# First four column tiles as plain fp32 products, loaded and weighted in half rows

## The chip, the cores and the metric

One Trainium2 chip, all eight of its cores, one program on each. Core c computes rows 1024c to 1024c+1023 of the result from its own copies of the inputs; the cores do not talk to each other. The metric is the device time of the slowest core in microseconds, as the median of several runs.

## The reference

A graph attention layer with a residual and a layer norm, on 8192 nodes with 256 features:

```
Wh = X @ W.T
s_i = Wh @ r[:256]; s_j = Wh @ r[256:]
e = s_i[:, None] + s_j[None, :]
e = where(e >= 0, e, 0.2 * e); e = where(A == 0, -inf, e)
out = gelu(softmax(e, axis=1) @ Wh)          # exact gelu
y = layernorm(x + out)                       # eps 1e-5
```

`x` is 8192x256 fp32, `A` 8192x8192 int32, `W` 256x256, `r` 512x1.

## The kernel before

Per core the attention is a product of a 1024x8192 weight matrix with an 8192x258 matrix (256 features, the softmax denominator, one column of padding). The 8192 neighbours are 64 **tiles** of 128 (index k), four tiles to a **group** (index g). The core's own 1024 rows are the first two groups. exp(leaky_relu(s_i + s_j)) is split so that no exponential is taken per edge: with R from s_i, X from s_j and V = exp(0.2 s_j), an edge's weight is max(R, X) times a gate from the adjacency matrix, and V scales the features.

The work on a tile:

- SyncE loads its 128x1024 slice of the transposed adjacency (`adj_in`, 512 KB, eight slots) and, by group, 512 KB of `x` (the own two groups into `x_res`, the others into `x_in`).
- ScalarE turns it into `gates` (L371), takes X and V of a group from the scores (`factors`, L380 and L381), makes `Vx` = V times x (L386), and rounds `Vx` to `Vx_hi` (L396) and the weights to `P_hi` (L402), both in fp32r.
- VectorE makes the scores of a group (L504, one instruction for a tile), cuts them to a range (L511), makes `weights` (L531) and what the rounding lost, `P_lo` (L540) and `Vx_lo` (L546).
- TensorE adds up three fp32r products for each tile and each of eight 128-row blocks: P_hi x Vx_hi (L644), P_hi x Vx_lo (L645), P_lo x Vx_hi (L652). Each has 258 columns; the eight sums fill all of PSUM.

Each engine follows an order written out by hand. The loop is over **steps**: tiles 0 to 3 are steps of one tile, then two tiles in a step up to tile 55, then four late steps of four tiles and half of the rows. In a step VectorE does `weigh(i)`, then `low_weights(i-1)`, and in the first step of a group `low_x`, and then two scores of two groups later. ScalarE does `high_weights(i)`, then the gates of about three steps later, and once in a group `factors`, four times `scale_x`, and `high_x` of the next group.

Ahead of the loop stands a start that no other work covers: TensorE forms W'r (L624) from `w_in` and `r_in`; VectorE takes the scores of the own rows from `x_res` (L487) and cuts them (L494); ScalarE makes `R_own` (L413) and eight diagonal matrices `R_diag` (L420); TensorE spreads them over all partitions (L632); and the result is copied to `R_row` in two halves, by VectorE (L555) and ScalarE (L438). The weighing of tile 0 (L525) needs these, X of group 0 and the first gate. A few idle products (L617, L628, L635) run in the gaps of TensorE. After the loop come transpose (L138), product with W (L145), gelu (L131) and layer norm.

Of the kernel before, what the change touches and what calls it, by code (L numbers as in the profile page):

```python
# [7 lines left out]
U8 = mybir.dt.uint8  # L8
ALU = mybir.AluOpType
# [3 lines left out]
P = 128  # L13
# [4 lines left out]
WARM_EARLY, WARM_W, WARM_ROW = 6, 4, 2  # L18
# [15 lines left out]
class Parts:  # L34


    def __init__(self, n, f, o, rows):
# [9 lines left out]

        self.LOADS = [(k, 1) for k in range(self.GT)] + [(k, 2) for k in range(self.GT, self.NK, 2)]

        self.LATE = self.NK - 2 * self.GT
        self.STEPS = [(k, n, 0, rows) for k, n in self.LOADS if k < self.LATE] + [
# [11 lines left out]
    def load_of(self, k):  # L65

        return (k, 0) if k < self.GT else (self.GT + (k - self.GT) // 2, k % 2)

    def load_in_slot(self, i, slots):

        at = self.LOADS[i][0] % slots
        return sum(1 for k, _ in self.LOADS[:i + 1] if k % slots == at)
# [126 lines left out]
class Shared:  # L199


    def __init__(self, nc, ctx, c):
# [6 lines left out]
        self.r_in = sb("r_in", [P, 2 * c.OB])  # L209
        self.w_in = sb("w_in", [P, c.OB, c.F])  # L210
# [20 lines left out]
def fast_part(nc, sem, m, c, x, adjT, W, WT, r, out, done):  # L231

    LOADS, STEPS, NS, GT, NG, NV, WC, HALF = c.LOADS, c.STEPS, c.NS, c.GT, c.NG, c.NV, c.WC, c.HALF
    ADJ, GR, PW, PH, WR, XR = 8, 5, 2, 3, 3, 4
# [3 lines left out]
    with ctx:  # L238
# [5 lines left out]
        gates = sb("gates", [P, GR, 2, c.ROWS], U8)  # L244
        R_row = sb("R_row", [P, c.ROWS])
        S_own_cut = sb("S_own_cut", [P, NV])
        R_own = sb("R_own", [P, NV])
        R_diag = sb("R_diag", [P, NV, P])
# [6 lines left out]
        Vx = sb("Vx", [P, 2, GT, WC])  # L255
# [14 lines left out]
        r_loaded, w_loaded, wT_loaded = (sem(n) for n in ("r_loaded", "w_loaded", "wT_loaded"))  # L270
        own_loaded = [sem(f"x_own_loaded{g}") for g in range(OWN)]
        x_loaded = [sem(f"x_loaded{i}") for i in range(XR)]
        adj_loaded = [sem(f"adj_loaded{i}") for i in range(ADJ)]
        consts, ones_ready = sem("consts_ready"), sem("ones_ready")
        row_first = sem("R_row_first_half_ready")
        src_product, dst_product = sem("wr_src_product"), sem("wr_dst_product")
        src_ready, dst_ready = sem("wr_src_ready"), sem("wr_dst_ready")
        s_own_ready, s_own_cut, R_own_ready = sem("s_i_ready"), sem("s_i_cut"), sem("R_own_ready")
        diag_ready, row_product, row_ready = sem("R_diag_ready"), sem("row_product"), sem("R_row_ready")
# [13 lines left out]
        def hi_count(k):  # L293


            return k + 1 if k < GT else GT + k // GT

        def filled(i):

            return slice(0, STEPS[i][1] * STEPS[i][3])  # L300

# [10 lines left out]
        def on_sync(sp):  # L312
            def load_adj(i):
                k, n = LOADS[i]
                if k + n > ADJ:
                    sp.wait_ge(gated, c.load_of(k + n - 1 - ADJ)[0] + 1)
                at = k % ADJ
                sp.dma_start(adj_in[:, at:at + n, :], adj_g[k // GT][:, k % GT:k % GT + n, :]).then_inc(
# [651 lines left out]
```

## Time and profile before

| | us |
|---|---|
| median of three runs (229.55 to 229.6) | 229.56 |
| the profiled execution | 229.97 |
| its span, slowest core (core 2) | 228.2 |
| spans of the eight cores | 226.7 to 228.2 |
| VectorE busy | 206.7 |
| TensorE busy | 211.2 |
| ScalarE busy | 182.4 |

The span is what lies between the first and the last instruction of the slowest core; 1.8 us of the profiled execution lie around it. Lines of the timeline give the start, the duration and the instruction. Instructions of one engine overlap a little (the next starts some 0.08 us before the recorded end of the last), so that what an instruction costs its engine is the distance from start to start.

### The profile page before, as it was taken

To read this page: it belongs to the slowest core of one execution; us is meant where nothing else is said; L and a number is where in the kernel's file an instruction comes from. 1 tells how busy PE (TensorE), PEld (TensorE's weight loads), DVE (VectorE), ACT (ScalarE), POOL (GpSimd) and SP (SyncE) were. 2 spreads that over 40 slices of the span, in tenths; PEclk is the share of its full clock that TensorE was granted. 3 is DMA by queue.
4 is the path that set the end of the run, shared out by engine and by line. 5 is a ranking of instruction groups with operands and counts; after the bars stand their busy time and mean duration, and the time that the engine had idled before them with its cause. 6 is when DMAs were issued, how large, how long until landed. Compare 5 with 4: busy or idle time off the path is not lost.

```text
span 228.2 us, 4157 instructions; the slowest of 8 cores (226.7 to 228.2 us)
## 1 busy us (share of the span) xinstructions
PE 211.2 (93%) x1622; PEld 201.7 (88%) x1622; DVE 206.7 (91%) x340; ACT 182.4 (80%) x232; POOL 4.5 (2%) x15
## 2 busy tenths in 40 slices
PE   8677779999999999999999999999999999999950
PEld 7326778999999999999999999999999999999940
DVE  0769999999999999999999999999999999993681
ACT  2589999997979797979797979799999885563440
POOL 1000000000000000000000000000000000000130
PEclk9979999999999999999999999999999999999996
DMA  6999998989496959596949596999950000000121
GB/s 151 255 323 372 310 350 281 252 254 279 149 280 191 273 188 251 181 251 197 281 144 275 159 258 199 262 299 330 306 178 0 0 3 0 3 0 1 47 94 55
DMA packets 8935, 43.83 MB, mean 192 GB/s; under 512 B 1104, under 2 KB 2384, under 8 KB 5072
## 3 DMA queue, kind: packets, MB, share of 16 engines
q1 hardware_dynamic: 8768, 43.26, 63.9%
q8 instruction: 15, 0.25, 0.5%
q10 hardware_dynamic: 144, 0.26, 0.3%
q14 instruction: 8, 0.07, 0.1%
HBM read 42.47 MB, written 1.05 MB: 191 GB/s over the span
## 4 chain that ended last, share of the span: by engine, by line
DVE 61%; PE 17%; issue 12%; DMA 5%; ACT 1%; SPq 1%; POOL 0%; POOLq 0%; DVEq 0%
DVE P_lo L540 26%; DVE weights L531 23%; DVE products L504 8%; PE acc L652 6%; DMA adj_in<-adjT 5%; PE acc L644 4%; PE acc L645 4%; PE acc L145 2%; DVE Vx_lo L546 1%; PE acc L138 1%; DVE y L181 0%; DVE S_cut L511 0%; ACT gates L371 0%; DVE stats L165 0%; SPq L329 0%
## 5 line engine op out<-in xcount | busy, mean ns | idle before, releaser
L644 PE MATMUL acc<-Vx_hi,P_hi 128*128 128x258 f32 x512 | 125.2, 284 | 2.2 <-ACT P_hi L402 2.2
L645 PE MATMUL acc<-Vx_lo,P_hi 128*128 128x258 f32 x512 | 124.4, 282 | 0.0
L644 PEld LDWEIGHTS acc<-Vx_hi,P_hi 128*128 128x128 f32 x512 | 96.8, 189 | 3.5 <-issue 2.6
L645 PEld LDWEIGHTS acc<-Vx_lo,P_hi 128*128 128x128 f32 x512 | 96.7, 189 | 0.1
L531 DVE SCALAR_TENSOR_TENSOR weights<-R_row,X,gates 128x1024 f32<-128x1024 f32 (+1 forms) x71 | 79.5, 1171 | 0.4
L402 ACT CAST P_hi<-weights 128x2048 fp32r<-128x2048 f32 (+1 forms) x34 | 61.4, 1807 | 18.5 <-DVE weights L531 18.3
L540 DVE TENSOR_TENSOR P_lo<-weights,P_hi 128x2048 fp32r<-128x2048 f32 (+1 forms) x34 | 73.7, 2169 | 0.0
L652 PE MATMUL acc<-Vx_hi,P_lo 128*128 128x258 f32 x512 | 69.5, 287 | 2.9 <-DVE P_lo L540 2.8
L652 PEld LDWEIGHTS acc<-Vx_hi,P_lo 128*128 128x128 f32 x512 | 64.0, 189 | 6.0 <-DVE P_lo L540 6.0
L371 ACT ACTIVATE gates<-adj_in 128x2048 uint8<-128x2048 int32 (+1 forms) x34 | 61.2, 1807 | 0.8 <-DMA adj_in<-adjT 0.8
L386 ACT ACTIVATE Vx<-x_in,Vx 128x256 f32<-128x256 f32 x56 | 23.8, 498 | 0.0
L504 DVE SCALAR_TENSOR_TENSOR products<-x_in,wr_dst 128x256 f32<-128x256 f32 x56 | 21.6, 430 | 0.0
L546 DVE TENSOR_TENSOR Vx_lo<-Vx,Vx_hi 128x1032 fp32r<-128x1032 f32 (+1 forms) x19 | 20.3, 1066 | 0.0
L396 ACT CAST Vx_hi<-Vx 128x1032 fp32r<-128x1032 f32 (+1 forms) x19 | 17.5, 920 | 0.6
L487 DVE SCALAR_TENSOR_TENSOR products<-x_res,wr_src 128x256 f32<-128x256 f32 x8 | 2.9, 422 | 7.1 <-DMA x_res<-x 7.1
L159 DVE TENSOR_TENSOR y<-g,x_res 128x256 f32<-128x256 f32 x8 | 3.4, 422 | 5.2 <-ACT g L131 5.2
L189 POOL TENSOR_TENSOR rstd<-var_e,power 128x1 f32<-128x1 f32 (+1 forms) x5 | 3.5, 699 | 218.3 <-DVE var_e L174 218.3
L131 ACT ACTIVATE g<-acc,rden 128x256 f32<-128x256 f32 x8 | 3.8, 474 | 4.9 <-PE acc L145 4.9
L145 PE MATMUL acc<-wT_in,hT 128*128 128x256 f32 x32 | 7.6, 380 | 0.0
L117 ACT ACTIVATE h<-acc 128x257 f32<-128x257 f32 x8 | 3.1, 386 | 5.0 <-PE acc L652 4.9
L145 PEld LDWEIGHTS acc<-wT_in,hT 128*128 128x128 f32 x32 | 5.7, 190 | 0.7
L632 PE MATMUL acc<-R_diag,ones 128*128 128x512 f32 x4 | 2.9, 815 | 2.7 <-ACT R_diag L420 2.7
(56 smaller groups left out, 73.0 us busy)
## 6 DMA issues: line engine op xcount, KB each, us to landing
adj_in<-adjT SPq DMA_DIRECT2D x30, 1024.0 KB, 10.2
x_in<-x SPq DMA_DIRECT2D x14, 512.0 KB, 4.1
adj_in<-adjT SPq DMA_DIRECT2D x4, 512.0 KB, 12.7
x_res<-x SPq DMA_DIRECT2D x2, 512.0 KB, 6.3
out<-y SPq DMA_DIRECT2D x8, 128.0 KB, 2.3
w_in<-W ACTq DMA_DIRECT2D x1, 256.0 KB, 2.8
wT_in<-WT SPq DMA_DIRECT2D x1, 256.0 KB, 12.9
r_in<-r SPq DMA_DIRECT2D x1, 2.0 KB, 2.5
```

What stands on the lines that cost most here:

```text
L145: last = self.nc.tensor.matmul(self.product(v), self.m.hT[:, v % self.SLOTS, bass.ts(b, P)], self.m.wT_in[:, b, :], start=(b == 0), stop=( ...
L371: nc.scalar.activation(gates[:, i % GR, 0:n, :], adj_in[:, at:at + n, :], ACT.Abs, scale=GATE).then_inc(gated, 1)
L386: nc.scalar.activation(Vx[:, g % 2, t, 0:c.F], x_tile(g, t), ACT.Copy, scale=Vx[:, g % 2, t, c.F:c.F + 1]).then_inc(Vx_ready, 1)
L396: nc.scalar.copy(Vx_hi[:, g % WR, t:t + n, :], Vx[:, g % 2, t:t + n, :]).then_inc(Vx_hi_ready, 1)
L402: nc.scalar.copy(P_hi[:, i % PH, filled(i)], weights[:, i % PW, filled(i)]).then_inc(hi_ready, 1)
L504: nc.vector.scalar_tensor_tensor(out=products[:, t, :], in0=x_tile(g, t), scalar=1.0, in1=m.wr_dst[:], op0=ALU.mult, op1=ALU.mult, accum_o ...
L531: nc.vector.scalar_tensor_tensor(out=weights[:, i % PW, bass.ts(t, rows)], in0=R_row[:, first:first + rows], scalar=X[:, k0 + t:k0 + t + 1 ...
L540: nc.vector.tensor_tensor(P_lo[:, i % PH, filled(i)], weights[:, i % PW, filled(i)], P_hi_read[:, i % PH, filled(i)], ALU.subtract).then_i ...
L546: nc.vector.tensor_tensor(Vx_lo[:, g % WR, t:t + n, :], Vx[:, g % 2, t:t + n, :], Vx_hi_read[:, g % WR, t:t + n, :], ALU.subtract).then_in ...
L644: nc.tensor.matmul(m.acc[:, v, 0:WC], weight, Vx_hi[:, g % WR, place, :], start=(k0 + t == 0), stop=False)
L645: nc.tensor.matmul(m.acc[:, v, 0:WC], weight, Vx_lo[:, g % WR, place, :], start=False, stop=False)
L652: last = nc.tensor.matmul(m.acc[:, v, 0:WC], weight, Vx_hi[:, g % WR, place, :], start=False, stop=(k0 + t == c.NK - 1))
```

## The change

Tiles 0 to 3 are no longer split. Their weights go into TensorE as fp32 against `Vx` as fp32, one product (`full_products`) instead of three, and `P_hi`, `P_lo`, `Vx_hi` and `Vx_lo` of group 0 are gone. These tiles are eight steps of half the rows: the first halves of the four tiles, then the second halves (`FULL` = 8). Their adjacency is loaded and gated by halves of 256 KB too. Tiles 4 to 7 are steps and loads of one tile.

The start is made by halves: own scores of group 0, scores of group 0, three half weighings, own scores of group 1, a half weighing, scores of group 1, four half weighings. The row of R is spread by products of a broadcast column of `R_own` with the identity (`spread_row`), without `R_diag`; the first weighing of each half reads it from PSUM and ScalarE then copies it to `R_row` (`row_half`). The second half's `spread_row` stands on TensorE behind the products of three half steps.

The scores are no longer cut ahead of the exponentials; one cut at the end serves the test of the range. `W` comes with `r` as two more columns, on ScalarE's queue; the load of `r_in` on SyncE's is gone. `Vx` has three buffers in place of two. ScalarE takes the gates of the second halves before it scales `x` of group 1.

```diff
+        self.FULL = 2 * self.GT
+        self.LOADS = [(k, 1, h * self.HALF, self.HALF) for h in range(2) for k in range(self.GT)] + [
+            (k, 1, 0, rows) for k in range(self.GT, 2 * self.GT)] + [(k, 2, 0, rows) for k in range(2 * self.GT, self.NK, 2)]
...
-            sp.dma_start(m.r_in[:], r).then_inc(r_loaded, 16)
...
+            load_own(0)
             load_adj(0)
             load_adj(1)
+            load_own(1)
+            for i in range(2, len(LOADS)):
...
+            row_factors(0)
+            gate(0)
+            factors(0)
+            scale_x(0)
+            gate(1)
+            scale_x(1)
+            row_half(0)
+            gate(2)
+            scale_x(2)
+            row_factors(1)
+            gate(3)
+            scale_x(3)
+            gate(4)
+            row_half(1)
+            for i in range(GT + 1, FULL):
+                gate(i)
+            scaled_group(1)
+            gate(FULL)
+            for load in range(FULL + 1, gates_due(FULL - 1)):
+                gate(load)
...
+                if k == 2 * GT - 1:
+                    scaled_group(2)
+                elif k == 2 * GT + 2:
+                    scaled_group(3)
+                elif g >= 3 and g + 1 < NG and k % GT == 0 and i < NS - 2:
+                    scaled_group(g + 1)
...
+            own_scores(0)
             scores(0)
+            for i in range(3):
+                weigh(i)
+            own_scores(1)
+            weigh(3)
+            scores(1)
+            for i in range(GT, FULL):
+                weigh(i)
+            for i in range(FULL, NS):
...
+            def full_products(i):
+                k, _, first, rows = STEPS[i]
+                pe.wait_ge(weighted, i + 1)
+                pe.wait_ge(Vx_ready, k + 1)
+                for v in range(first // P, (first + rows) // P):
+                    last = nc.tensor.matmul(m.acc[:, v, 0:WC], weights_at(i)[:, v * P - first:v * P - first + P],
+                                            Vx[:, 0, k, :], start=(k == 0), stop=False)
+                last.then_inc(multiplied, 1)
...
+            for i in range(FULL):
+                if i == GT - 1:
+                    spread_row(1)
+                if i == GT:
+                    pe.wait_ge(row_ready, 2)
+                full_products(i)
```

What stands in a row at the start, by engine. A row names the line, the operation, the tiles and what it waits for. VectorE, from the scores of group 0 to the weighing of tile 2 before (`products,S` are scores, `acc` is the spread row in PSUM):

```order
L504 SCALAR_TENSOR_TENSOR products,S<-x_res,wr_dst 128x256 [waits wr_dst_ready,x_own_loaded0]
L504 SCALAR_TENSOR_TENSOR products,S<-x_res,wr_dst 128x256 x3
L511 TENSOR_SCALAR S_cut<-S 128x4 [waits s_j_ready]
L555 COPY R_row<-acc 128x512 [waits row_product]
L525 SCALAR_TENSOR_TENSOR weights<-R_row,X,gates 128x512 [waits R_row_first_half_ready,X_ready,adj_gated]
L525 SCALAR_TENSOR_TENSOR weights<-R_row,X,gates 128x512 [waits R_row_ready]
L546 TENSOR_TENSOR Vx_lo<-Vx,Vx_hi 128x258 [waits Vx_hi_ready]
L504 SCALAR_TENSOR_TENSOR products,S<-x_res,wr_dst 128x256 [waits x_own_loaded1]
L504 SCALAR_TENSOR_TENSOR products,S<-x_res,wr_dst 128x256 x3
L511 TENSOR_SCALAR S_cut<-S 128x4 [waits s_j_ready]
L531 SCALAR_TENSOR_TENSOR weights<-R_row,X,gates 128x1024 [waits X_ready,adj_gated]
```

VectorE in the same place now, up to the weighing of tile 4:

```order
L522 SCALAR_TENSOR_TENSOR products,S<-x_res,wr_dst 128x256 [waits s_i_ready] x3
L544 SCALAR_TENSOR_TENSOR weights<-acc,X,gates 128x512 [waits row_product,X_ready,adj_gated]
L544 SCALAR_TENSOR_TENSOR weights<-R_row,X,gates 128x512 [waits R_row_half_ready,X_ready,adj_gated] x2
L510 SCALAR_TENSOR_TENSOR products,S_own<-x_res,wr_src 128x256 [waits s_j_ready,wr_src_ready,x_own_loaded1]
L510 SCALAR_TENSOR_TENSOR products,S_own<-x_res,wr_src 128x256 [waits s_j_ready] x3
L544 SCALAR_TENSOR_TENSOR weights<-R_row,X,gates 128x512 [waits R_row_half_ready,X_ready,adj_gated]
L522 SCALAR_TENSOR_TENSOR products,S<-x_res,wr_dst 128x256 [waits s_i_ready,x_own_loaded1]
L522 SCALAR_TENSOR_TENSOR products,S<-x_res,wr_dst 128x256 [waits s_i_ready] x3
L544 SCALAR_TENSOR_TENSOR weights<-acc,X,gates 128x512 [waits row_product,X_ready,adj_gated]
L544 SCALAR_TENSOR_TENSOR weights<-R_row,X,gates 128x512 [waits R_row_half_ready,X_ready,adj_gated] x3
L544 SCALAR_TENSOR_TENSOR weights<-R_row,X,gates 128x1024 [waits step_multiplied,R_row_half_ready,X_ready,adj_gated]
```

The own scores of group 1 moved from ahead of everything to behind the third half weighing; cuts, copy and the low parts of group 0 are gone.

ScalarE, from the gate of tile 2 to the rounding of the weights of tile 3 before (`Vx<-S_cut` and `X<-S_cut` are the factors of group 1):

```order
L371 ACTIVATE gates<-adj_in 128x1024 [waits adj_loaded2]
L402 CAST P_hi<-weights 128x1024 [waits weights_ready]
L386 ACTIVATE Vx<-x_res,Vx 128x256 [waits V_ready]
L396 CAST Vx_hi<-Vx 128x258 [waits Vx_ready]
L371 ACTIVATE gates<-adj_in 128x1024 [waits adj_loaded3]
L380 ACTIVATE Vx<-S_cut 128x4 [waits s_j_cut]
L381 ACTIVATE X<-S_cut,shift 128x4
L402 CAST P_hi<-weights 128x1024 [waits weights_ready]
```

ScalarE now, from the copy of the second half of the row (`row_half(1)`) to the first rounding of weights, those of tile 4:

```order
L440 COPY R_row<-acc 128x512 [waits weights_ready]
L385 ACTIVATE gates<-adj_in 128x512 [waits adj_loaded1]
L385 ACTIVATE gates<-adj_in 128x512 [waits adj_loaded2]
L385 ACTIVATE gates<-adj_in 128x512 [waits adj_loaded3]
L397 ACTIVATE X<-S,shift 128x4 [waits s_j_ready]
L398 ACTIVATE Vx<-S 128x4
L403 ACTIVATE Vx<-x_res,Vx 128x256 [waits V_ready] x4
L412 CAST Vx_hi<-Vx 128x1032 [waits consts_ready,Vx_ready]
L385 ACTIVATE gates<-adj_in 128x1024 [waits adj_loaded4]
L385 ACTIVATE gates<-adj_in 128x1024 [waits adj_loaded5]
L424 CAST P_hi<-weights 128x1024 [waits weights_ready]
```

What was spread over four steps, between the roundings of weights, is now one block between the copy of the row and the gate of tile 4 (`adj_loaded4`).

## Rows read from the trace of the kernel before

**Rows 1.** The page: busy time by engine, and the chain that ended last.

```profile
PE 211.2 (93%) x1622; PEld 201.7 (88%) x1622; DVE 206.7 (91%) x340; ACT 182.4 (80%) x232; POOL 4.5 (2%) x15
...
DVE 61%; PE 17%; issue 12%; DMA 5%; ACT 1%; SPq 1%; POOL 0%; POOLq 0%; DVEq 0%
```

**Rows 2.** Busy time in stretches: PE, PEld, DVE, ACT, POOL, clock, DMA, GB/s.

```profile
60.00:80.00 20.00, 20.00 (x165) 19.64 (x164) 20.00 (x26) 17.02 (x15) 0.00 (x0) 1.00 0.83 242
```

**Rows 3.** Timeline of VectorE, 17 to 75 us: start, duration, instruction.

```profile
18.16 1.28 DVE L531 SCALAR_TENSOR_TENSOR weights<-R_row,X,gates 128x1024 f32<-128x1024 f32 x1
19.36 0.42 DVE L546 TENSOR_TENSOR Vx_lo<-Vx,Vx_hi 128x258 fp32r<-128x258 f32 x1
19.70 1.22 DVE L540 TENSOR_TENSOR P_lo<-weights,P_hi 128x1024 fp32r<-128x1024 f32 x1
...
28.26 2.48 DVE L531 SCALAR_TENSOR_TENSOR weights<-R_row,X,gates 128x1024 f32<-128x1024 f32 x2
...
50.70 2.48 DVE L531 SCALAR_TENSOR_TENSOR weights<-R_row,X,gates 128x1024 f32<-128x1024 f32 x2
53.09 0.16 DVE L511 TENSOR_SCALAR S_cut<-S 128x4 f32<-128x4 f32 x1
53.16 2.28 DVE L540 TENSOR_TENSOR P_lo<-weights,P_hi 128x2048 fp32r<-128x2048 f32 x1
55.36 1.23 DVE L546 TENSOR_TENSOR Vx_lo<-Vx,Vx_hi 128x1032 fp32r<-128x1032 f32 x1
...
62.48 2.48 DVE L531 SCALAR_TENSOR_TENSOR weights<-R_row,X,gates 128x1024 f32<-128x1024 f32 x2
```

**Rows 4.** The chain that ended last, in order of time, after 203 us.

```profile
203.49 0.87 PE acc L138 x8
204.36 1.94 PE acc L652 x16
206.30 3.45 PE acc L145 x16
```

**Rows 5.** Timeline of SyncE's queue, then the landing of the two first adjacency loads.

```profile
1.20 0.88 SPq L329 DMA_DIRECT2D x_res<-x  x2
2.13 0.92 SPq L318 DMA_DIRECT2D adj_in<-adjT  x2
...
DMA to landing us min/median/max: 10.7/11.1/11.5
```

**Rows 6.** Timeline of the start, all engines, up to 16 us.

```profile
6.67 0.42 DVE L487 SCALAR_TENSOR_TENSOR products<-x_res,wr_src 128x256 f32<-128x256 f32 x1 [6.67 <-DMA x_res<-x]
...
13.93 0.28 ACT L381 ACTIVATE X<-S_cut,shift 128x4 f32<-128x4 f32 x1
...
14.31 0.75 DVE L525 SCALAR_TENSOR_TENSOR weights<-R_row,X,gates 128x512 f32<-128x512 f32 x1 [1.67 <-ACT X L381]
...
14.95 0.58 ACT L438 COPY R_row<-acc 128x512 f32<-128x512 f32 x1
```

**Rows 7.** Timeline of ScalarE, 17 to 75 us.

```profile
21.28 1.05 ACT L371 ACTIVATE gates<-adj_in 128x1024 uint8<-128x1024 int32 x1
22.24 0.19 ACT L380 ACTIVATE Vx<-S_cut 128x4 f32<-128x4 f32 x1
...
33.65 1.91 ACT L371 ACTIVATE gates<-adj_in 128x2048 uint8<-128x2048 int32 x1
35.46 1.70 ACT L386 ACTIVATE Vx<-x_in,Vx 128x256 f32<-128x256 f32 x4
37.19 1.06 ACT L396 CAST Vx_hi<-Vx 128x1032 fp32r<-128x1032 f32 x1
```

**Rows 8.** Busy time in stretches of 1 us, columns as in rows 2.

```profile
13.00:14.00 1.00, 1.00 (x3) 0.48 (x2) 0.00 (x0) 1.00 (x3) 0.00 (x0) 0.50 1.10 274
```

**Rows 9.** Core 0, timeline of VectorE: its first score and its weighing of tile 1.

```profile
7.60 0.43 DVE L487 SCALAR_TENSOR_TENSOR products<-x_res,wr_src 128x256 f32<-128x256 f32 x1 [7.60 <-DMA x_res<-x]
...
17.75 1.29 DVE L531 SCALAR_TENSOR_TENSOR weights<-R_row,X,gates 128x1024 f32<-128x1024 f32 x1
```

More of the change, by code:

```diff
@@ L17 @@
 EPS = 1e-5
-WARM_EARLY, WARM_W, WARM_ROW = 6, 4, 2
+WARM_EARLY, WARM_W, WARM_ROW = 6, 2, 1
 GATE = 255.0
@@ L393, in high_x, with scaled_group @@
+            def high_x(g):
+                act.wait_ge(Vx_ready, GT * g + GT)
+                if g == 1:
                     act.wait_ge(consts, 2)
-                if g >= WR:
+                if g > WR:
                     act.wait_ge(multiplied, c.last_step_of(g - WR) + 1)
-                nc.scalar.copy(Vx_hi[:, g % WR, t:t + n, :], Vx[:, g % 2, t:t + n, :]).then_inc(Vx_hi_ready, 1)
+                nc.scalar.copy(Vx_hi[:, g % WR], Vx[:, g % VR]).then_inc(Vx_hi_ready, 1)
+            def scaled_group(g):
+                factors(g)
+                for t in range(GT):
+                    scale_x(GT * g + t)
+                high_x(g)
@@ L429, in on_scalar @@
             nc.scalar.copy(m.wr_dst[:], ps_dst).then_inc(dst_ready, 1)
-            for h in range(2):
-                row_factors(h)
-                row_diagonals(h)
+            row_factors(0)
             gate(0)
@@ L435, in on_scalar @@
             scale_x(0)
-            high_x(0, 1)
-            act.wait_ge(row_product, 2)
-            nc.scalar.copy(R_row[:, HALF:], ps_row[1]).then_inc(row_ready, 1)
             gate(1)
-            for i in range(NS):
+            scale_x(1)
[14 more added lines that the diff above has]
+            for i in range(FULL, NS):
                 k = STEPS[i][0]
@@ L517, in weigh @@
                 dve.wait_ge(X_ready, k0 // GT + 1)
[L518 to L528 removed]
+                if i == FULL:
+                    dve.wait_ge(multiplied, GT)
+                elif i == FULL + 2:
+                    dve.wait_ge(multiplied, FULL)
+                elif i >= TWO:
+                    dve.wait_ge(lo_ready, [2, 4][i - TWO] if i < TWO + PW else i - PW - FULL + 1)
@@ L529, in weigh @@
+                if i in (0, GT):
+                    dve.wait_ge(row_product, i // GT + 1)
+                    row = ps_row[i // GT]
+                else:
+                    dve.wait_ge(row_ready, 1 if i < GT else 2)
+                    row = R_row[:, first:first + rows]
                 for t in range(n):
-                    load, place = c.load_of(k0 + t)
-                    nc.vector.scalar_tensor_tensor(out=weights[:, i % PW, bass.ts(t, rows)], in0=R_row[:, first:first + rows],
+                    nc.vector.scalar_tensor_tensor(out=weights_at(i)[:, bass.ts(t, rows)], in0=row,
@@ L532, in weigh @@
                                                    scalar=X[:, k0 + t:k0 + t + 1],
-                                                   in1=gates[:, load % GR, place, first:first + rows],
+                                                   in1=gates[:, (k0 + t) % GR, first:first + rows],
                                                    op0=ALU.max, op1=ALU.mult).then_inc(weighted, 1)
             def low_weights(i):
-                dve.wait_ge(hi_ready, i + 1)
-                if i >= PH:
+                dve.wait_ge(hi_ready, i - FULL + 1)
@@ L557, in on_vector @@
+            weigh(3)
+            scores(1)
+            for i in range(GT, FULL):
+                weigh(i)
+            for i in range(FULL, NS):
                 k = STEPS[i][0]
```

251 lines of the change are left out of this document (110 added, 141 removed).

## The prediction

> **What bounds the kernel now.** The page comes first: VectorE has 61% of the chain that ended last, with TensorE's busy share no lower [rows 1]. Then busy time by stretches: between 60 and 80 us VectorE and TensorE are both busy all the time, ScalarE 17.0 of 20 us [rows 2]. Which of the two sets the pace is in VectorE's timeline: it never idles, and the first weighing of a group stands at 50.70 and the next at 62.48, 11.78 us for four tiles [rows 3]. TensorE could do them faster: 16 products of 258 columns take 1.94 us [rows 4], so 96 take 11.64. VectorE leads by a hair, and it does so from the weighing of tile 1 at 18.16 [rows 3] on. So the end moves with the time at which VectorE reaches a given step, less what is taken from each group behind it. My mark is the weighing of tile 12, 50.70 in core 2 [rows 3]: from there the order of both kernels is the same but for the cuts.
>
> **Steady groups.** A cut costs VectorE 0.07 us, from 53.09 to 53.16 [rows 3]. The twelve for groups 4 to 15 stand behind the mark; all go: -0.85 us. The one cut over all tiles at the end falls where VectorE waits for the sums, so I cost it at nothing (one cut, below 0.2 us, if that cover is gone). The added waits of the scores are for scores long done: 0, at worst 0.05 for each of some 44 behind the mark, +2.
>
> TensorE's room: a fp32 product of 256 columns costs 0.43 us (16 records, two for a product, in 3.45 us [rows 4]), so the 32 plain products cost 13.9 us against 96 x 0.121 = 11.6 for the split ones, +2.3. They lie beside VectorE's start. The split tiles begin at about 28.5 us. Eleven groups behind the mark VectorE is at 50.7+11 x 11.78 = 180.3; to be level there TensorE needs 48 tiles of 24 products and the first 32 of the next pair, 144 us. It has 8 us to spare, and the 2.3 are hidden. The idle products taken out (three) stand in gaps: nothing.
>
> **The start, by hand.** Prices, from start to start: a score 0.42 less 0.08 of overlap, 0.345; a half weighing 0.75 less 0.08, 0.68; the half copy 0.5 [rows 6]. A full weighing 1.20, `P_lo` 1.14 of one tile and 2.20 of two, `Vx_lo` of a group 1.15 [rows 3]. On ScalarE a gate 0.96 of one tile (21.28 to 22.24) and 1.81 of two; half a tile lies on the line through both, 0.53; four times `Vx` 1.73; `Vx_hi` 0.96 [rows 7]. A crossing between engines adds about 0.1. What leaves VectorE in the start is about 4 x 1.14 for `P_lo`, 4 x 0.34 for `Vx_lo`, the copy of R_row and the early cuts: some 7 us. The question is how much idle time comes in.
>
> (a) *First scores.* `x_res` is issued 0.46 us earlier, at r's place (0.74 for 1.20 [rows 5]). The first score moves from 6.67 [rows 6] to 6.2, call it S. Eight scores end at S+2.9; X takes 0.28; the first half weighing starts at S+3.3 = 9.5, for 14.31 before [rows 6]. The spread row takes four products of 128 columns, 0.11 a record [rows 4], 0.9 us, and is there by S+2.9.
>
> (b) *To the fifth half weighing.* Its end, T, decides the rest. ScalarE runs gate, x, gate, x, copy, gate: the copy ends at S+5.4, the third gate at S+5.9. Then weighing 2 (0.7), own scores of group 1 (1.4), `R_own` (0.3), the fourth gate (0.6, behind `R_own` in ScalarE's order), weighing 3 (0.7), scores (1.4), weighing 4 (0.75), with four crossings: T = S+12.05 = 18.25, if the loads are there. The third gate needs about 2.1 MB of the queue (W, both `x_res`, three halves). Before, 1.83 MB had landed with tile 0 at 2.13+10.7 = 12.85 and 2.35 MB with tile 1 at 14.1 [rows 5]; halfway, less the 0.46, is 13.0. That is 1.4 us later than the gate would run. So T = 13.0+6.55 = 19.55 in core 2. Bounds: 18.25 if the early halves land in time, 21 if they land as late as 14.4.
>
> (c) *T to the weighing of tile 4.* All on ScalarE in a row: copy 0.5, three half gates 1.6, factors of group 1 0.4, four x 1.73, `Vx_hi` 0.96, gate of tile 4 0.96, with crossings 6.4. VectorE's three other half weighings end at T+3.2 and it then idles 3.2 us. Start of tile 4: 25.95, for 28.26 before [rows 3], a lead of 2.3.
>
> (d) *Tile 4 to tile 8.* VectorE's row: weighings, low parts and half of the scores of group 2, 8.9 us to the end of the weighing of tile 7. Then ScalarE must round it (0.95), gate tiles 10 and 11 (1.81) and only then takes the factors of group 2 (0.3), which now stand behind both. With crossings 12.2; VectorE's own work is 10.9, so it idles 1.3. (e) *Tile 8 to tile 12* the same way: two weighings of two tiles, `P_lo` of one, `Vx_lo`, four scores, 8.45; then rounding 1.81, gate 1.81, factors 0.3, with crossings 12.55, 0.3 more than VectorE's own work. Before, VectorE waited for no factors in this stretch.
>
> Sum at the mark: 19.55+6.4+12.2+12.55 = 50.7, as before: 0.0. The lead of 2.3 us at tile 4 is spent: between there and the mark VectorE has four scores more and the low part of one tile less to do, 0.7 in all with the split steps, and the idle time of (d) and (e) is 1.6. Core 0, whose first score is at 7.60 and whose weighing of tile 1 at 17.75 [rows 9], comes out the same: S = 7.15, T = 19.2, mark 50.35 for 17.75+32.54 = 50.29.
>
> **Sum:** 0.0-0.85, from 229.97 for the profiled execution to 229.1. The median of the runs shown is 0.4 lower, 229.56: forecast 228.7 us, VectorE still the bound.
>
> **Rivals.** (1) *The third half load is late: slower.* Everything behind it in (b) is one chain, so a microsecond there is one at the end. It decides from 13.9 us on (the sum is then zero), less than the 14.1 of tile 1 before [rows 5]. For it: eight loads of 256 KB stand where four of 512 KB stood, each with rows half as long, and a second `x_res` ahead of the third. Against it: 0.26 MB less are ahead than tile 1 had. At 15.5 us it gives +2.5-0.85 = 231.2; at 14.5, 230.2. I take 230.4. The Trainium skill (DMA: Bandwidth & Descriptors, Rules for kernel authors) wants at least 1 MiB in a DMA for full rate and so speaks against halves; no row of this trace has such a half. By that rule this rival would be the likelier one.
>
> (2) *TensorE at half clock in the plain products: no change.* The second spread of the row stands behind three half steps of four products. At 0.43 us a product they are done 1 to 2 us before the fifth weighing asks. In core 2 the granted clock was 0.50 at 13 us [rows 8], behind gaps in TensorE's work. At 1.2 GHz each half step takes 3.5 us for 1.75; one and a half of them at that level put T about 1 us later: +1.0-0.85, 229.7. Against it: TensorE has less idle time ahead of that moment than before. The Trainium skill (TensorE: Matmul & The Clock Gate, HAM oscillation) says that short bursts of products between longer waits drop the clock to half; by it this case would hold in most cores.
>
> (3) *Loads in time: faster.* T = S+12.05 everywhere. Core 2 gains 1.3 more, but core 0 is at that limit already; with a first score 0.5 earlier still, the slowest core gains about 0.7 more: 228.0.
>
> (4) *The idle time of (c) to (e) is not there*, since ScalarE gets ahead of my row by row count: of the 4.8 us two come back, 226.7.
>
> (5) *It does not do what it says*: the split of group 0 was hidden anyway. Speaks against it: VectorE has no gap there, each operation taken away moves the next.
>
> **How the numbers follow.** Forecast 228.7 (228.1 to 229.1) 0.42; (1) 0.21; (2) 0.18; (3) 0.12; (4) 0.07. (5) is the same as the forecast's zero at the mark. Forecast, (3) and (4) are faster by over 0.2%, about what a measurement here can tell from no change, but a fifth of the forecast's own spread is not: faster 0.54. Same, 229.1 to 230.0: (2), that edge and the mild end of (1), 0.25. Slower 0.21. The range leaves out half of (4) and the upper part of (1): 227.2 to 230.6.
>
> **What would show it.** Right: VectorE's groups 11.71 us apart; the first half weighing near 9.5 to 10; idle time of VectorE of about 3 us ahead of the weighing of tile 4, released by a gate, and about 1 us ahead of tile 8, released by X; the weighing of tile 12 within 0.5 us of 50.7 in core 2. (1) is right if ScalarE's third gate waits for a DMA beyond 13.9 us. (2) is right if the fifth weighing waits for TensorE with the clock at 0.50. Wrong altogether: TensorE without idle time from tile 4 on, so that it has become the bound, or a group distance other than 11.7.

## The result and the profile after

| | before | after |
|---|---|---|
| median, us | 229.58 | 232.13 |
| ratio, 95% interval | | 1.0099 (1.0084 to 1.0113) |
| profiled execution | 229.97 | 232.17 |
| its span, slowest core | 228.2 | 230.4 |
| spans of the eight cores | 226.7 to 228.2 | 227.0 to 230.4 |

The changed kernel is 1.0% slower. One of its four runs, at 241.5 us, had a granted clock of 0.86 on two cores and is left out of the ratio. The forecast was 228.7 us with a range up to 230.6, so both the sign and the range were wrong. The page of the profile (core 2), busy time, chain and loads:

```profile
PE 211.8 (92%) x1596; PEld 203.6 (88%) x1596; DVE 199.2 (86%) x319; ACT 177.8 (77%) x225; POOL 4.5 (2%) x15
...
q1 hardware_dynamic: 9488, 43.26, 55.7%
q10 hardware_dynamic: 144, 0.26, 0.6%
...
DVE 40%; PE 21%; issue 11%; ACT 10%; DVEq 1%; POOL 0%; POOLq 0%; ACTq 0%
...
L656 PE MATMUL acc<-Vx,weights 128*128 128x258 f32 x64 | 14.9, 386 | 0.8 <-DVE weights L544 0.7
...
w_in<-Wr ACTq DMA_DIRECT2D x1, 258.0 KB, 7.0
```

Against [rows 1], VectorE is busy for 7.5 us less (199.2 for 206.7), close to the prediction's count of the removed work (some 7 us in the start and 0.85 of cuts), and the kernel is still slower: more idle time came in than work left. ScalarE's share of the chain went from 1% to 10%. The last row is the one to notice: W with r in its rows takes 7.0 us to land in core 2. In the same place of the kernel before, the row of W was:

```profile
w_in<-W ACTq DMA_DIRECT2D x1, 256.0 KB, 2.8
```

Timeline of the start of the changed kernel, core 2 (start, duration, instruction, and in brackets the idle time before it with its releaser):

```profile
0.74 0.40 ACTq L442 DMA_DIRECT2D w_in<-Wr  x1
...
0.74 0.39 SPq L338 DMA_DIRECT2D x_res<-x  x1
...
7.77 3.78 PE L636 MATMUL acc<-w_in 128*128 128x256 f32 x8 [3.85 <-DMA w_in<-Wr]
...
9.88 0.37 ACT L446 COPY wr_src<-acc 128x256 f32<-128x256 f32 x1 [7.22 <-PE acc L636]
10.37 0.42 DVE L510 SCALAR_TENSOR_TENSOR products<-x_res,wr_src 128x256 f32<-128x256 f32 x1 [10.37 <-ACT wr_src L446]
...
13.96 0.75 DVE L544 SCALAR_TENSOR_TENSOR weights<-acc,X,gates 128x512 f32<-128x512 f32 x1 [0.44 <-ACT X L397]
```

TensorE stands idle for 3.85 us ahead of W'r, and the first score comes at 10.37, released by `wr_src`. Before it came at 6.67, released by `x_res` [rows 6]. Further down, VectorE's waits and the steps that the prediction named:

```profile
21.75 0.75 DVE L544 SCALAR_TENSOR_TENSOR weights<-acc,X,gates 128x512 f32<-128x512 f32 x1
23.68 2.08 DVE L544 SCALAR_TENSOR_TENSOR weights<-R_row,X,gates 128x512 f32<-128x512 f32 x3 [1.18 <-ACT gates L385]
28.78 1.28 DVE L544 SCALAR_TENSOR_TENSOR weights<-R_row,X,gates 128x1024 f32<-128x1024 f32 x1 [3.02 <-ACT gates L385]
...
40.94 2.48 DVE L544 SCALAR_TENSOR_TENSOR weights<-R_row,X,gates 128x1024 f32<-128x1024 f32 x2 [1.36 <-ACT gates L385]
...
53.52 2.48 DVE L544 SCALAR_TENSOR_TENSOR weights<-R_row,X,gates 128x1024 f32<-128x1024 f32 x2 [0.46 <-ACT gates L385]
...
65.24 1.28 DVE L544 SCALAR_TENSOR_TENSOR weights<-R_row,X,gates 128x1024 f32<-128x1024 f32 x1
```

The first of these is the fifth half weighing, then come the last three, tile 4, tile 8, the mark (tile 12) and the next group. The mark stands at 53.52 for 50.70 [rows 3], 2.82 us later, and the groups behind it are 11.72 us apart for 11.78. So everything that was lost was lost ahead of 54 us: +2.82 less the cuts behind it (12 x 0.06 = 0.7), and the span shows +2.2.

### The profile page after: what moved, and what is told of

The parts are those of the page before. It is cut to its first block, busy times and chain, and to the rows that moved or that the text cites. A ratio compares the mean times of both kernels' runs of the same rounds, so it can differ in the third digit from the quotient of the medians.

```text
span 230.4 us, 4140 instructions; the slowest of 8 cores (227.0 to 230.4 us)
## 1 busy us (share of the span) xinstructions
PE 211.8 (92%) x1596; PEld 203.6 (88%) x1596; DVE 199.2 (86%) x319; ACT 177.8 (77%) x225; POOL 4.5 (2%) x15
## 3 DMA queue, kind: packets, MB, share of 16 engines
HBM read 42.47 MB, written 1.05 MB: 189 GB/s over the span
## 4 chain that ended last, share of the span: by engine, by line
DVE 40%; PE 21%; issue 11%; ACT 10%; DVEq 1%; POOL 0%; POOLq 0%; ACTq 0%
DVE weights L544 19%; DVE P_lo L553 15%; PE acc L676 6%; PE acc L684 6%; PE acc L677 6%; ACT gates L385 5%; DVE products L522 4%; ACT P_hi L424 3%; PE acc L150 2%; ACT Vx L403 1%; PE acc L143 1%; DVE y L186 0%; DVE stats L170 0%; DVEq L541 0%; DVE y L164 0%
## 5 line engine op out<-in xcount | busy, mean ns | idle before, releaser
L676 PE MATMUL acc<-Vx_hi,P_hi 128*128 128x258 f32 x480 | 118.6, 286 | 1.1 <-DVE Vx_lo L558 0.9
L677 PE MATMUL acc<-Vx_lo,P_hi 128*128 128x258 f32 x480 | 117.9, 285 | 0.0
L676 PEld LDWEIGHTS acc<-Vx_hi,P_hi 128*128 128x128 f32 x480 | 92.0, 192 | 1.8 <-DVE Vx_lo L558 1.3
L677 PEld LDWEIGHTS acc<-Vx_lo,P_hi 128*128 128x128 f32 x480 | 91.7, 191 | 0.1
L553 DVE TENSOR_TENSOR P_lo<-weights,P_hi 128x2048 fp32r<-128x2048 f32 (+1 forms) x32 | 68.7, 2147 | 0.0
L385 ACT ACTIVATE gates<-adj_in 128x2048 uint8<-128x2048 int32 (+2 forms) x40 | 62.0, 1562 | 0.0
L558 DVE TENSOR_TENSOR Vx_lo<-Vx,Vx_hi 128x1032 fp32r<-128x1032 f32 x15 | 18.4, 1223 | 0.0
L412 ACT CAST Vx_hi<-Vx 128x1032 fp32r<-128x1032 f32 x15 | 15.9, 1057 | 0.5
L656 PE MATMUL acc<-Vx,weights 128*128 128x258 f32 x64 | 14.9, 386 | 0.8 <-DVE weights L544 0.7
L656 PEld LDWEIGHTS acc<-Vx,weights 128*128 128x128 f32 x64 | 11.8, 190 | 3.5 <-DVE weights L544 1.6
L510 DVE SCALAR_TENSOR_TENSOR products<-x_res,wr_src 128x256 f32<-128x256 f32 x8 | 2.9, 420 | 10.4 <-ACT wr_src L446 10.4
```

The lines of the kernel that those rows point to most:

```text
L385: nc.scalar.activation(gates[:, k % GR:k % GR + n, first:first + rows], adj_in[:, at:at + n, first:first + rows], ACT.Abs, scale=GATE).the ...
L412: nc.scalar.copy(Vx_hi[:, g % WR], Vx[:, g % VR]).then_inc(Vx_hi_ready, 1)
L553: nc.vector.tensor_tensor(P_lo[:, i % PH, filled(i)], weights_at(i), P_hi_read[:, i % PH, filled(i)], ALU.subtract).then_inc(lo_ready, 1)
L558: nc.vector.tensor_tensor(Vx_lo[:, g % WR], Vx[:, g % VR], Vx_hi_read[:, g % WR], ALU.subtract).then_inc(Vx_lo_ready, 1)
L656: last = nc.tensor.matmul(m.acc[:, v, 0:WC], weights_at(i)[:, v * P - first:v * P - first + P], Vx[:, 0, k, :], start=(k == 0), stop=False)
L676: nc.tensor.matmul(m.acc[:, v, 0:WC], weight, Vx_hi[:, g % WR, place, :], start=False, stop=False)
```

## Why W is late

In the kernel before, r's small load went out on SyncE's queue at 0.74 and `x_res` at 1.20, 0.46 us behind W. The change takes the small load away, and W and `x_res` start in the same instant. In every core of the changed kernel the two now end together, W 0.1 to 0.2 us behind the first `x_res`. Landing in us after the issue, for cores 0 to 7:

| | W | first `x_res` |
|---|---|---|
| before | 2.9 3.2 2.8 3.4 2.9 2.8 2.9 2.9 | 6.4 6.0 5.4 6.1 6.3 5.6 6.2 5.4 |
| after | 4.9 6.8 7.0 5.1 5.1 6.6 5.7 6.7 | 4.7 6.6 6.8 5.0 4.9 6.4 5.5 6.5 |

My first theory was that the start in the same instant is the cause; its rivals were the form of the load (rows of 1032 bytes, r packed in) and a cause behind the start.

**A small load first.** The changed kernel with a load of 2 KB ahead of `x_res`, which nobody uses:

```diff
+            sp.dma_start(held[:], x[0:P, 0:4]).then_inc(held_loaded, 16)
             load_own(0)
```

> The changed kernel with one edit: a load of 2 KB (128 rows of 16 bytes of x, used by nobody) stands first on SyncE's queue again, so that x_res of group 0 is issued at about 1.2 us and not at 0.74; W keeps r in its rows. Theory A (W and x_res, started together, share the DMA engines and end together): W lands 2.8 to 3.4 us after its issue as in the kernel before, the first score starts at 6.7 to 7.6 us, and by the rest of the hand schedule, which held to 0.1 us, the time is 232.1 less about 3, 229.1 (228.6 to 229.6). Theory B (the rows of 1032 bytes are slow to load): W still lands after 5 to 7 us, the time stays at 232 (231.6 to 232.4).

Measured: 231.16 us against 230.29 for the kernel before on the same chip, ratio 1.0036 (1.0023 to 1.0049). W lands after 3.2 to 4.7 us and the first scores stand at 6.6 to 8.1. Of the 1.0% lost, 0.63 points are gone, some 1.45 us, half of what was expected. The rest has another cause, which the timeline of ScalarE in the slowest core (core 6) of this run shows:

```profile
13.02 0.56 ACT L443 COPY R_row<-acc 128x512 f32<-128x512 f32 x1
14.85 0.63 ACT L388 ACTIVATE gates<-adj_in 128x512 uint8<-128x512 int32 x1 [1.27 <-DMA adj_in<-adjT]
```

That is the third gate, and it waits for its load until 14.85. The prediction had it at 13.0, and its first rival, "the third half load is late", began to decide at 13.9. The fifth half weighing ends at 20.59+0.75 = 21.34, which is S+13.27 with the first score at 8.07, 1.2 us over the S+12.05 that holds when the loads are in time. In all eight cores of this run the third gate waits for its load, and it starts at 13.5 to 14.9.

**W and r apart.** To test the form: W in rows of 1024 bytes, r by itself behind it on ScalarE's queue, `x_res` first on SyncE's.

```diff
-            act.dma_start(m.w_in[:], Wr...)
+            act.dma_start(m.w_in[:], W...)
+            act.dma_start(m.r_in[:], r).then_inc(r_loaded, 16)
```

> The changed kernel with one edit: W in rows of 1024 bytes and r as a load of its own behind it, both on ScalarE's queue; x_res still comes first on SyncE's. Theory A (sharing): W lands after 5 to 7 us, the time is 232 or, with r behind it, up to 232.6. Theory B (the shape of the rows): W lands after about 3 us and the time falls to about 229.1.

Measured: 235.38 us, 1.0212 (1.0193 to 1.0230). W lands after 4.7 to 7.4 us in its old form too, so the form isn't the cause. The load of r, 2 KB, takes longer than W: 7.7 to 10.4 us from its issue. That was not expected. W'r waits for r, and the time is some 3 us above the expected one here and in the next run.

**The kernel before with the same start.** Nothing of the change but the order of the first loads:

```diff
-            sp.dma_start(m.r_in[:], r).then_inc(r_loaded, 16)
+            act.dma_start(m.r_in[:], r).then_inc(r_loaded, 16)
```

> The kernel before with one edit: r's load goes from the head of SyncE's queue to behind W on ScalarE's, so that x_res is issued at 0.74. Theory A: W lands after 5 to 7 us here too, the first score moves from 6.7 to about 10, and the kernel before gets slower by 2 to 3.5 us, 231.6 to 233. Theory B: W lands as before, and the time is 229.1 to 229.6.

Measured: 235.63 us, 1.0224 (1.0204 to 1.0243). The old kernel loses more than the whole change does by having `x_res` start together with W and r behind it. Timeline of its start, core 7:

```profile
0.74 0.86 SPq L328 DMA_DIRECT2D x_res<-x  x2
0.74 0.41 ACTq L422 DMA_DIRECT2D w_in<-W  x1
...
1.18 0.46 ACTq L423 DMA_DIRECT2D r_in<-r  x1
...
11.30 2.93 PE L624 MATMUL acc<-w_in,r_in 128*128 128x256 f32 x6 [7.38 <-DMA r_in<-r]
```

**The kernel before with r in W's rows.** The same without the lone small load, so exactly the change's own treatment of W and r and nothing else of it:

```diff
-            sp.dma_start(m.r_in[:], r).then_inc(r_loaded, 16)
...
-    ... m.r_in[:, at:at + 1].to_broadcast([P, P]), m.w_in[:, o, :]
+    ... m.w_in[:, o, c.F + side:c.F + side + 1].to_broadcast([P, P]), m.w_in[:, o, 0:c.F]
```

> The kernel before with one part of the change alone: W with r in its rows on ScalarE's queue, no load of r, so that x_res is the first load on SyncE's queue at 0.74. Theory A (W and x_res, started together, end together): W lands 5 to 7 us after its issue in place of 2.8 to 3.6, the first score starts at 8.3 to 10.4, and the kernel before is 1.5 to 3 us slower: ratio 1.007 to 1.013. If the change's W is late for a reason of its own start, W lands at about 3 us and the ratio is 0.998 to 1.001.

Measured: 232.12 against 230.01 us, 1.0083 (1.0055 to 1.0110). W lands after 4.9 to 6.7 us, the first scores stand at 7.6 to 10.1. This one part of the change, put into the kernel before, costs nearly what the whole change costs.

The Trainium skill (DMA: Bandwidth & Descriptors, Queues, rings and completion order) says that each DMA engine goes round between the queues that have work and changes from one to the next only at the end of a packet. By that rule W and `x_res` share the engines, and the landings agree: with both in flight from the same instant, W ends 0.1 to 0.2 us behind an `x_res` of twice its size, in every core. How the turns fall between the two no run here shows.

Part of the delay of the first score is TensorE's. In the changed kernel cores 3 and 4 both start W'r at 5.90, after 1.98 us of idle time. Core 3 takes 1.99 us for the eight records and has its first score at 7.56; core 4 takes 3.78 and has it at 8.50. So 0.9 us of the first score hang on the rate of these records. Core 2 and four others take 3.78 as well, core 6 takes 3.38. Duration of one record in ns (min, median, max), first and last start; changed kernel, core 3, then core 4:

```profile
L636 PE MATMUL acc<-w_in x8: 377/379/482, 5.9 to 7.5; 128*128 128x256 f32 x8
```

```profile
L636 PE MATMUL acc<-w_in x8: 634/634/796, 5.9 to 9.0; 128*128 128x256 f32 x8
```

The plain products of 258 columns have the same two durations: 381 ns in core 2 of the changed kernel at a granted clock of 1.00, and 639 in core 2 of the last experiment below, between 12 and 17 us, at 0.50. So the durations of W'r in core 4 are those of the half clock, though the granted clock of this stretch is shown as 1.00 in both cores. What decides between the two levels there stays open: the idle time ahead of W'r is the same.

## The late third half

**The load of the second own group moved behind the third half.** Two half loads and `x_res` of group 1 stood ahead of it. The run was made on top of the version with both of ScalarE's moves (below), to see whether the order of loads alone sets the landing:

```diff
             load_adj(1)
+            load_adj(2)
             load_own(1)
-            for i in range(2, len(LOADS)):
+            for i in range(3, len(LOADS)):
```

> The kernel with both edits, and the load of x_res of group 1 behind the third half load in place of ahead of it. With the small load first, the third half weighing started 7.7 us after the first score in core 2, for 6.1 by hand: its gate waited for the load. If that load is what is late, the third weighing comes up to 1.5 us earlier and the time falls by 0.5 to 1.5 us below the kernel with both edits; if all loads of this stretch are late alike (the own scores of group 1 then wait for x_res), within 0.4 us of it.

Measured: 227.11 us, 0.9862 (0.9830 to 0.9893), against 0.9861 without the move. In the cores where the third gate still waits, it now starts at 12.2 to 13.4 instead of 12.9 to 14.9, but `x_res` of group 1 lands only at 14.0 to 15.0, and in five cores the own scores wait for it. In the mean of the cores the fifth half weighing starts 0.6 us earlier (18.9 for 19.5); at the mark 0.2 is left (47.5 for 47.8), as ScalarE's gate of tiles 8 and 9 waits for its load in some cores, and VectorE for up to 0.64 us ahead of tile 8. So the order of these two loads alone is worth next to nothing.

Why was it 14.2 in core 2 and not 13.0? In the changed kernel the third half lands at 12.8 to 13.3 in cores 0, 3, 4 and 6, and at 14.0 to 14.2 in cores 1, 2, 5 and 7. In the first four the first `x_res` has landed at 5.4 to 6.2, in the others only at 7.1 to 7.5. So most of the difference between the cores is there before the halves: in core 2 the prediction had the first `x_res` at 6.2, and it landed at 0.74+6.8 = 7.5. The first experiment shows the same: the third gate starts 6.7 to 7.4 us behind the landing of the first `x_res`, which varies from 6.3 to 8.0. Why one core's first load is later than another's stays open.

Behind that load, in core 2 of the changed kernel, the DMA engines are about as busy as before while the halves are in flight, but they first move fewer bytes and then more. Stretches of the changed kernel, core 2 (PE, PEld, DVE, ACT, POOL busy, granted clock, DMA share, GB/s):

```profile
10.00:14.00 4.00, 4.00 (x18) 3.15 (x16) 2.98 (x17) 1.77 (x7) 0.00 (x0) 1.00 0.95 171
14.00:18.00 4.00, 3.25 (x14) 2.49 (x14) 2.69 (x6) 2.81 (x6) 0.00 (x0) 1.00 1.05 399
```

The same stretches of the kernel before, core 2:

```profile
10.00:14.00 4.00, 2.96 (x5) 1.21 (x6) 2.57 (x13) 2.71 (x8) 0.00 (x0) 0.81 1.00 333
14.00:18.00 4.00, 3.13 (x8) 1.20 (x8) 3.19 (x11) 3.94 (x9) 0.00 (x0) 0.76 0.98 340
```

171 GB/s for 333 where the third half should land, and 399 behind it. In this first stretch the rate is lower than before in all eight cores (171 to 243 GB/s for 273 to 355). From 10 to 18 us it is lower in six (285 for 336 in core 2, 249 for 351 in core 1) and a little higher in cores 3 and 6 (318 for 308); the mean of the cores is 286 for 328. The landings come in a bunch: `x_res` of group 1 is there at 2.14+9.0 = 11.1, the third half at 3.11+11.1 = 14.2, and the next two at 14.9 and 15.4. The Trainium skill's rule on the size of a load (DMA: Bandwidth & Descriptors, Rules for kernel authors), which the prediction weighed, speaks for rival (1), and the lower rate agrees with it in direction. But no run loads whole tiles in the changed kernel, and the first `x_res` is late in these cores too. How much of the delay is the size of the loads stays open.

## The cuts

The kernel before without the cuts of the neighbours' scores, these going straight into the exponentials with one cut at the end:

```diff
-                elif k % GT == 0 and 2 < g + 1 < NG and i < NS - 2:
-                    cut_scores(g + 1)
...
-            nc.scalar.activation(X[:, v], S_cut[:, v], ...
+            nc.scalar.activation(X[:, v], m.S[:, v], ...
```

> The kernel before with one edit: the scores of neighbours are not cut ahead of the exponentials; one cut over all tiles at the end serves the test of the range. This is the term of steady groups by itself: twelve cuts of 0.07 behind the mark are 0.85 us, with the four ahead of it 1.1: 228.5 (228.3 to 228.8), groups 11.71 us apart. If the cuts hide beside other work, 229.6.

Measured: 228.95 us, 0.9937 (0.9920 to 0.9955), 1.3 to 1.45 us less. The first weighings of its groups stand at 50.52 and 62.24 in core 2, 11.72 apart, so the twelve cuts behind the mark gave 12 x 0.06 = 0.72 us of the 0.85 in the prediction's sum. The other half of the gain is not resolved by this run; the cuts of groups 0 to 3 and what waited for them stand ahead of the mark.

## The idle time on ScalarE's side

The prediction located 3.2 us of idle time ahead of tile 4, 1.3 ahead of tile 8 and 0.3 ahead of tile 12, all made by ScalarE's written order. If that is so, moving instructions on ScalarE must give it back. All of these runs but two have the small load first.

**Gates of the second halves ahead of the copy of the row:**

```diff
-            gate(4)
-            row_half(1)
-            for i in range(GT + 1, FULL):
+            for i in range(GT, FULL):
                 gate(i)
+            row_half(1)
```

> The kernel of the small load first (1.0036 of the kernel before), with one edit on ScalarE: the gates of the second halves of tiles 1 to 3 stand ahead of the copy of the row's second half and not behind it, in the 1.9 us in which ScalarE waited for that copy's turn. Theory C (the 3 us that VectorE waits for the gate of tile 4 are a plain sum of what stands in ScalarE's row from the copy on): three gates of 0.53 leave that row, the wait falls from 3.0 to about 1.9 (VectorE also reaches its three half weighings 0.5 earlier), the weighing of tile 4 and everything behind it come 1.6 us earlier: ratio 0.9967, 229.5. Theory D (adjacency loads bound this stretch): the gates wait for their loads, and the time stays within 0.3 us of the small-load kernel, ratio 1.0036.

Measured: 231.21 us, 1.0041 (1.0023 to 1.0058), no gain over 1.0036. The gain was there and was given back. ScalarE, core 3:

```profile
31.98 1.05 ACT L427 CAST P_hi<-weights 128x1024 fp32r<-128x1024 f32 x1 [0.32 <-DVE weights L546]
34.20 1.91 ACT L388 ACTIVATE gates<-adj_in 128x2048 uint8<-128x2048 int32 x1 [1.17 <-DMA adj_in<-adjT]
36.02 1.03 ACT L427 CAST P_hi<-weights 128x1024 fp32r<-128x1024 f32 x1
38.32 1.91 ACT L388 ACTIVATE gates<-adj_in 128x2048 uint8<-128x2048 int32 x1 [1.27 <-DMA adj_in<-adjT]
40.14 0.28 ACT L400 ACTIVATE X<-S,shift 128x4 f32<-128x4 f32 x1
```

VectorE, same run and core:

```profile
25.99 1.28 DVE L546 SCALAR_TENSOR_TENSOR weights<-R_row,X,gates 128x1024 f32<-128x1024 f32 x1 [1.88 <-ACT gates L388]
...
40.52 2.48 DVE L546 SCALAR_TENSOR_TENSOR weights<-R_row,X,gates 128x1024 f32<-128x1024 f32 x2 [3.72 <-ACT gates L388]
```

The wait ahead of tile 4 fell from 3.02 to 1.88. But the gates of tiles 8 and 9 and of 10 and 11 now ask for loads that aren't there, the factors of group 2 stand behind both gates, and the wait ahead of tile 8 rose from 1.36 to 3.72.

**Factors of groups 2 and 3 ahead of rounding and gate,** with the scores of group 2 a step earlier on VectorE:

```diff
-                high_weights(i)
-                for load in range(gates_due(i - 1), gates_due(i)):
-                    gate(load)
-                if k == 2 * GT - 1:
-                    scaled_group(2)
+                if k in (2 * GT - 1, 2 * GT + 2):
+                    factors(2 if k < 2 * GT else 3)
+                high_weights(i)
+                if k == 2 * GT - 1:
+                    scale_group(2)
+                for load in range(gates_due(i - 1), gates_due(i)):
+                    gate(load)
...
```

> The kernel of the small load first, with one edit in the order of tiles 4 to 12: the four scores of group 2 are taken one step earlier on VectorE, and ScalarE takes the factors of groups 2 and 3 ahead of the rounding and the gate behind which they stood, with the scaling of group 2 ahead of its gate. Theory C: VectorE's waits ahead of tile 8 (1.36 us) and tile 12 (0.46) go, all but 0.1, and the mark moves by 1.7 to 1.9 us: ratio 0.996, 229.4. Theory D (something else, a load or TensorE, stands right behind these waits): less than 0.5 us comes of it, ratio above 1.0015.

Measured: 228.92 us, 0.9932 (0.9904 to 0.9959), better than expected: 1.04 points, 2.4 us, from the order of a few instructions on ScalarE and VectorE.

**Both:**

> Both edits of the two runs before together, on the kernel of the small load first. Theory C: the two add up, 3.4 us, ratio 0.989, 227.7, faster than both kernels of this case. If they do not add up, a third wait (TensorE, or the loads of tiles 8 to 11) has taken their place and shows ahead of VectorE's weighings between tile 4 and tile 12.

Measured: 227.35 us, 0.9861 (0.9834 to 0.9889). VectorE's timeline in the slowest core (core 3) is the other side of the run above:

```profile
26.11 1.28 DVE L551 SCALAR_TENSOR_TENSOR weights<-R_row,X,gates 128x1024 f32<-128x1024 f32 x1 [1.89 <-ACT gates L388]
...
36.84 2.47 DVE L551 SCALAR_TENSOR_TENSOR weights<-R_row,X,gates 128x1024 f32<-128x1024 f32 x2
...
48.87 2.47 DVE L551 SCALAR_TENSOR_TENSOR weights<-R_row,X,gates 128x1024 f32<-128x1024 f32 x2
```

No wait is left from tile 4 to the mark, and it stands at 48.87. Tile 8 follows tile 4 after 10.73 us, for 12.16 in the changed kernel; the prediction's count of VectorE's own work there was 10.9. With the factors out of the way, the early gates do pay: 0.71 points on top of the 0.9932, where alone they gave nothing.

**Both, with W late again** (no small load, W and `x_res` together as in the change):

> The changed kernel with both edits of ScalarE's order (half gates and factors early), without the small load: x_res starts at 0.74 beside W again. Against the run with both edits and the small load (0.9861) this prices the late W by itself. Theory A: W lands after 5 to 7 us, the first score is 1.5 to 3 us later, of which the late third half load (14 to 15 us) would have taken about 1.5 anyway: 1 to 1.5 us slower than with the small load, ratio 0.991 to 0.993.

Measured: 228.53 against 230.01 us, 0.9934 (0.9910 to 0.9958). W lands after 5.0 to 6.6 us; against 0.9861 the late W costs 0.73 points, 1.7 us, and against the next run, made on the same chip, 0.68 points, 1.6 us. The price is about the same on two different versions (1.45 us between the change and its first experiment).

**Both, with W first on SyncE's queue** and `x_res` behind it, without the small load:

```diff
-            act.dma_start(m.w_in[:], Wr...)
+            sp.dma_start(m.w_in[:], Wr...)
             load_own(0)
```

> The kernel with both edits, without the small load, and with W (r in its rows) as the first load of SyncE's queue, ahead of x_res. Theory A: what matters is that W starts about half a microsecond ahead of x_res, not whose queue it is on; W lands after 3 to 4 us, ratio 0.985 to 0.988, as with the small load. If two queues side by side are needed for an early W, it lands late and the ratio is above 0.990.

Measured: 226.95 against 230.01 us, 0.9866 (0.9837 to 0.9896), the same as with the small load. W lands after 2.8 to 3.7 us. What counts is that W starts first, by whichever queue. This is the version to keep: it computes the whole reference, has no dead load, and is 1.3% faster than the kernel before.

## TensorE's room

The products of two half steps made twice, i = GT+1 and GT+2, 3.5 us of TensorE's time in the start:

```diff
-                for v in range(first // P, (first + rows) // P):
+                for v in [v for v in range(first // P, (first + rows) // P)
+                          for _ in range(2 if i in (GT + 1, GT + 2) else 1)]:
```

> The kernel with both edits and the small load, in which TensorE makes the eight plain products of two of the eight half steps (second halves of tiles 1 and 2) twice: 3.5 us more on TensorE in the start; these rows of the sum count twice, nothing else is changed. Theory E (TensorE's plain products lie beside VectorE's start, with some 3 us to the weighing that waits for them and 8 us to the steady groups): the time stays within 0.3 us of the kernel without them, ratio 0.985 to 0.988. Rival F (TensorE has become the bound behind the start, since VectorE is now 3 us earlier): up to 3.5 us slower, ratio up to 1.001.

Measured: 228.61 us, 0.9925 (0.9895 to 0.9955), 0.64 points or 1.5 us over the version without (its result counts these rows twice). VectorE, core 2; the second row stands alike in all eight cores, 1.42 or 1.43 us:

```profile
21.28 0.75 DVE L551 SCALAR_TENSOR_TENSOR weights<-acc,X,gates 128x512 f32<-128x512 f32 x1 [0.72 <-PE acc L653]
...
33.63 1.28 DVE L551 SCALAR_TENSOR_TENSOR weights<-R_row,X,gates 128x1024 f32<-128x1024 f32 x1 [1.42 <-PE acc L663]
```

The weighing of tile 6 needs a buffer of weights that TensorE's plain products still read. Of 3.5 us some 2.1 were hidden and 1.4 came through. So TensorE's plain products do lie beside VectorE's start, as the prediction said, but the room there is about 2 us in this faster version, and not the 8 us that it counted up to the end of the pass: a buffer's release comes long before.

The first row is the mechanism of rival (2), in this one core only, and ahead of the products that were doubled. TensorE, then the stretch, of the same run and core:

```profile
11.78 8.46 PE L663 MATMUL acc<-Vx,weights 128*128 128x258 f32 x24 [0.53 <-DVE weights L551]
20.08 1.05 PE L653 MATMUL acc<-ident,R_own 128*128 128x128 f32 x8
```

```profile
14.00:17.00 3.00, 3.00 (x8) 2.35 (x7) 1.59 (x6) 1.03 (x2) 0.00 (x0) 0.50 1.01 343
```

With the granted clock at 0.50 (1.2 GHz) between 14 and 17 us, three half steps took 8.46 us (5.82 in core 0, at 1.00), the second spread of the row stood behind them, and the fifth weighing waited 0.72 us. In the changed kernel no core shows that wait ahead of the fifth weighing, and the granted clock is 1.00 in all eight cores from 10 to 18 us.

## Why the prediction was wrong, by its steps

**The step that failed is (a), first scores.** It took the landing of W as unchanged and let `x_res` release the first score at 6.2. The removal of r's load took away the 0.46 us by which W had started first. W landed at 7.7 instead of 3.5, TensorE's products of W'r then took 0.47 us a record where they had taken 0.36, and S came out at 10.37, 4.2 us late. Nor did `x_res` land at 6.2: it came at 7.5 in core 2, and in the first experiment, with W in time, the first score of core 2 stands at 7.77. Three comparisons isolate the late W: put right in the changed kernel it gives back 1.45 us, put alone into the kernel before it costs 0.83%, and with both of ScalarE's moves it costs 1.6 us. The prediction called moving `x_res` forward a gain without asking what else shared the DMA engines in that instant.

**(b) To the fifth half weighing:** the row by row sum was right, S+12.13 for S+12.05. The term that was mis-sized is the third half load, estimated at 13.0 in core 2 and measured 14.2; in four of the eight cores the estimate held (12.8 to 13.3). In the changed kernel the late W covers it, the gate runs at 15.78 without a wait for it. With W in time it is the bound: the first experiment ends at +0.36%, 230.4 us on the scale of the first median, which is what rival (1) gave. By the rival's own scale (230.2 for a third half at 14.5, 231.2 at 15.5) the 14.85 of that run's slowest core gives some 230.5, so this part holds. What the rival did not foresee is that the first `x_res` is late as well, and the third half behind it. So the changed kernel has two faults, one behind the other, and the forecast missed one and underrated the other.

**(c)** 6.4 us to tile 4, idle 3.2: measured 6.28 and 3.02. **(d)** 12.2 with 1.3 idle: 12.16 and 1.36. The row names a gate as the releaser, but ScalarE takes X from 40.56 to 40.85 behind the gate of tiles 10 and 11, and the weighing starts at 40.94: it is X, as predicted. **(e)** 12.55 with 0.3: 12.58 and 0.46. **Steady groups:** 11.71 apart, measured 11.72. Added up from the measured S, (b) to (e) give 10.37+12.05+6.4+12.2+12.55 = 53.57 for the mark, which stood at 53.52.

**TensorE's room:** hidden, as predicted; the plain products took 14.9 us of records for 13.9. But its size was wrong, as the last experiment shows. **Rival (2)** was not there in the changed kernel and showed in one core of one experiment at 0.7 us for the 1.0 it was priced at. **Rival (3)** could not come true with the third half at 14.2 in core 2 and W late everywhere. **Rival (4)** and **(5)** fell: the idle time is there, in the places named.

Without the late W the kernel would have landed inside the range, still slower than before.

## What to carry to other kernels

A load that starts in the same instant as a larger one on another queue can end with it; what everything waits for should be issued first and alone, by whatever queue, and removing a "useless" small load can undo such a head start. Sum an engine's written order row by row: the idle time it predicts to 0.2 us is also the list of instructions to move, and here moving them was worth more (1.75 points) than the change cost. Try such moves together, since the gain of one can wait behind the fault that the other mends.

## What was not expected of the hardware

- 256 KB land after 2.8 to 3.4 us in the kernel before, with 0.46 us of head start over a load of 512 KB (2.8 to 4.7 over all versions with that head start), and after 4.9 to 7.0 us in the changed kernel, where both start together (4.5 to 7.4 over all such versions).
- 2 KB issued 0.44 us behind W on the same queue, with `x_res` starting in W's instant, land after 7.5 to 10.4 us; ahead of everything the same 2 KB took 2.5 to 2.9.
- A record of W'r (256 columns) lasts 634 ns in core 4 of the changed kernel and 379 in core 3, both after 1.98 us of idle time and with the granted clock shown as 1.00. A record of the plain products (258 columns) lasts 639 ns at a granted clock of 0.50 and 381 at 1.00. So the granted clock of the profile did not show the level of W'r here; the durations did.
- While loads of 256 KB were in flight, core 2 moved 171 and then 399 GB/s, with the DMA engines busy for 0.95 and 1.05 of the two stretches; three of these loads landed within 1.2 us of one another.
